# A two-layer transformer kernel: a router of half the operations with GpSimd held off, weights packed by chunk, the value bias of layer 0 moved, and a new order

## The chip, the cores and the metric

One Trainium2 chip, eight cores. Every core runs the same program on its own two of the 16 sequences, and no core talks to another. The metric is the device time of the slowest core in microseconds. An engine's name is given as in the profile: PE is TensorE (PEld its weight load), DVE is VectorE, ACT is ScalarE, POOL is GpSimd, SP issues transfers.

## The reference

Per sequence (256 tokens of 128 channels), all in fp32:

```
x0 = x;  n = layernorm(x)
x  = x0 + attention0(n)          # 16 heads of 64, causal, q k v and output with bias
        + routed(n)              # 4 experts, the best 2 of each token by softmax of n @ router_w + router_b;
                                 # each expert is an attention (16 heads of 8) over its own tokens
n  = layernorm(x)
x  = x + attention1(n)           # 16 heads of 64, causal, scores through 50 * tanh(s / 50)
       + ffn1(n)                 # 128 -> 512, h + amp * sin(theta + 0.1 h), relu, -> 128
```

## The kernel before

The program is one list of steps written out by hand (`ORDER`). Each word is `sequence:step:index`. Each engine walks the whole list in this order and does its own part of each step, so the list sets the order on all engines at once; semaphores join the parts. The steps that matter here:

- `Na`, `N0`, `T0`: variance, normalised x, its transpose. `xt_hi` and `xt_lo` are the two halves of x at reduced width. A product is three matmuls: hi by hi, hi by lo, lo by hi.
- `W:chunk`: a chunk of weights is split in the same way. ACT copies the raw chunk to `hi` (L755), then DVE (L1059) or POOL (L921, for `ffn_qk`, `ffn_v`, `l0_v`, `l0_qk2`, `l0_qk3`) subtracts to get `lo`.
- `RL`: router logits on PE (L475, 4 columns wide), DVE brings them out of PSUM in three linked operations, ACT takes the exponential `ex`. `RO`: function `route` on DVE, 25 operations that all lie in one queue: softmax, rank of each expert, and the tables `chosen`, `barred` and `shares`. `RQ`, `RK`, `RW` are PE's products of these tables (L515, L520) and wait for `routes_ready`, which the last operation of `route` signals.
- `Aq`, `Ak`, `Av`, `As`, `Ae`, `At`, `Ao`: layer-0 attention by pair of heads p (`Av`: value blocks; L539 and L475 on PE; `Av` leaves PSUM on DVE at L1103, with the bias row added). `Aq` and `Ak` are made for both sequences at once. `As` scores (PE L563, DVE L1117), `Ae` exponential (ACT L802, four activations), then DVE L1124 and POOL L931; `At` transposes (L574; one head leaves by ACT, one by DVE), `Ao` output (L584).
- `Fp`, `Fv`, `Fm`, `Fn`, `Fs`, `Fo`: routed attention by group g. `Fp`: q and k of a group; the k leaves PSUM by DVE at L1158. `Fm`: maxima (DVE L1175), `Fs`: scores and exponential (L663, ACT L876), `Fo`: sums and outputs (L687), of which DVE takes a 512-wide reciprocal (L1183) and POOL weighs the result (L962).
- `X1`, `T1`, `Cp`, `Cv`, `Cs`, `Co`, `Ct`: residual and layer 1. `Hp`, `Hs`, `Hr`: its feed-forward part (`Hs` holds the sine, for which ACT loads another table and then loads the first again). `X2`, `X3`: the end.

Most products of PE go to a ring of four PSUM banks (`PROJ`), scores to a ring of two pairs (`SCORES`). PE waits until the engine that empties a bank has read its last user, so an operation that is late on DVE stops PE at a step that has nothing else to do with it. The raw chunks of layer-0 weights lie in `probs_f` and `at`, the 768 KB bias row of the values in `y`; `l1_v` is loaded over it once the last `Av` has been read.

Of the kernel before, what the change touches and what calls it, by code (L numbers as in the profile page):

```python
# [84 lines left out]
1:Ae:3 0:W:l1_v 0:Fo:0 0:Ae:3 1:RO 0:Fs:1:0 0:Aq:4 0:Ao:2 0:Fs:1:1 0:Fp:3 0:Ak:4 0:Aq:5 0:Fm:2:0 1:At:3 1:Ao:2 0:As:4
0:At:3 1:RQ 1:As:4 0:Ae:4 0:As:5 1:Ae:4 0:Aq:6 0:Fn:2 0:Ao:3 1:Ao:3 0:Fm:3:1 0:Ak:6 0:At:4 1:At:4 1:As:5 0:As:6 0:Ak:7
0:Ae:5 1:Ae:5 1:Ao:4 0:Ao:4 1:SB 0:Fm:3:0 0:Ae:6 0:Fo:1 0:Fs:2:0 1:Fp:0 0:Aq:7 0:At:5 0:Fs:2:1 0:Fn:3 1:At:5 1:RK
0:As:7 1:As:6 0:Ae:7 0:Fo:2 0:Fs:3:0 0:Ao:5 0:At:6 1:Fm:0:0 1:Ao:5 1:Fp:1 0:At:7 0:Fs:3:1 0:Ao:6 1:RW 0:Ao:7 1:Fm:0:1
0:LV 0:Fo:3 0:W:l1_qk0 1:Ae:6 1:As:7 0:W:l1_qk1 0:X1 1:Ae:7 1:Fn:0 0:W:l1_qk2 1:At:6 1:Fs:0:0 1:WB 0:T1 0:W:l1_qk3
1:Ao:6 1:Fs:0:1 1:At:7 0:Cp:1 0:Cv:1 1:Fm:1:0 1:Fp:2 0:Cv:2 0:Cs:1 0:Cp:0 1:Fm:1:1 0:Hc 0:Cv:3 0:Cv:0 0:Cs:0 1:Fn:1  # L90
1:Fm:2:0 1:Fo:0 1:Fs:1:0 0:Co:1 0:Cp:2 1:Fs:1:1 1:Fp:3 0:Cp:5 0:Cs:2 0:Cp:3 1:Fm:2:1 0:Co:0 0:Cs:3 1:Fn:2 1:Fm:3:1
1:Fo:1 1:Fs:2:0 0:Ct:0 0:Co:3 1:Fs:2:1 0:Cp:4 0:Co:2 1:Fm:3:0 1:Fo:2 1:Fn:3 0:Cs:5 1:Ao:7 1:Fs:3:0 0:Ct:1 0:Cp:6
0:Cp:7 1:Fs:3:1 0:Co:5 0:Cs:4 1:Fo:3 1:X1 0:Cs:6 0:Co:4 0:Hp:0 1:T1 0:Hp:1 0:Ct:2 0:Cs:7 0:Co:6 1:Cp:0 1:Cp:1 1:Cv:2
1:Cv:3 1:Hp:1 1:Hp:0 1:Cv:1 1:Cs:1 1:Cs:0 1:Cv:0 1:Cp:3 1:Cp:2 0:Co:7 1:Cp:5 0:Hs 1:Co:1 1:Cs:3 1:Cs:2 1:Hr 1:Co:0
# [114 lines left out]
def blocks(nc, x, w_rt, w_ffn, w_l0, w_l1, w_ff1, w_out0, w_out1, w_o, w_ff2, cols, bias_v, b_o, rows_b, consts,  # L209
           out):  # L210
    with ExitStack() as ctx:
# [106 lines left out]
        def by_query(j, p):  # L318
# [423 lines left out]
        def _(act):  # L742
# [4 lines left out]
            def run(j, s):  # L747
                kind = s[0]
                if kind == "W":
# [153 lines left out]
        def _(pool):  # L903
            weighings = [0]

            def run(j, s):
# [4 lines left out]
                elif kind in ("SB", "T1"):  # L911
# [4 lines left out]
                    nc.gpsimd.tensor_tensor(x1[:, j, :, :], x1[:, j, :, :], b, ALU.add).then_inc(biased, 1)  # L916
                elif kind == "W" and s[1] in LO_BY_POOL:
# [68 lines left out]
        def _(dve):  # L986
# [32 lines left out]
            def route(j):  # L1019
# [329 lines left out]
```

## Time and profile before

| | |
|---|---|
| median of 3 runs | 257.44 us (255.90 to 257.68) |
| the profiled execution | 257.19 us |
| its span on the slowest core (core 2) | 255.3 us |
| spans of the eight cores | 247.3 to 255.3 us |
| PE busy on core 2 | 233.5 us (91%), 1962 matmuls |
| DVE, ACT, POOL busy on core 2 | 179.4, 148.8, 90.5 us (70%, 58%, 35%) |

The span runs from the first to the last instruction of a core; 1.9 us lie around it. Matmuls are pipelined and overlap, so PE's durations are read from start to start. The granted clock is 1.00 where PE has its full 2.4 GHz and 0.50 where it has 1.2 GHz.

### The profile page before, as it was taken

How to read it: one execution, taken by the hardware profiler on the slowest of the kernel's cores; microseconds unless marked ns; L12 is line 12 of the kernel's file. 1: busy time of each engine (PE TensorE's matmuls, PEld its weight loads, DVE VectorE, ACT ScalarE, POOL GpSimd, SP SyncE). 2: the span in 40 equal slices, each digit the busy share in tenths (PEclk: the TensorE clock that was granted, in tenths of full speed). 3: DMA queues.
4: the chain of work that ended last, by engine and by line, in shares of the span. 5: the costliest groups of instructions: out<-in, count | busy, mean ns of one | idle time of the engine just before them, and what ended most of it. 6: DMA issues, size and time to landing. Idle time of an engine off the chain costs nothing.

```text
span 255.3 us, 5541 instructions; the slowest of 8 cores (247.3 to 255.3 us)
## 1 busy us (share of the span) xinstructions
PE 233.5 (91%) x1962; PEld 166.9 (65%) x1962; DVE 179.4 (70%) x449; ACT 148.8 (58%) x322; POOL 90.5 (35%) x138
## 2 busy tenths in 40 slices
PE   0868999999958999999999999999999999979995
PEld 0646776765345774645595756747465997979995
DVE  6797598799997599585865798685926287783121
ACT  2353858777760895965548753636272177996500
POOL 4460759062490318736065413403040430121100
PEclk9995699999995999999999999999999999999999
DMA  6990000200000000000500000000000120000001
GB/s 127 254 320 26 3 1 0 85 1 4 0 3 0 1 3 1 3 0 3 167 0 1 3 0 3 0 4 0 3 0 3 35 89 3 0 3 0 5 0 41
DMA packets 5194, 7.60 MB, mean 30 GB/s; under 512 B 672, under 2 KB 3888, under 8 KB 5168
## 3 DMA queue, kind: packets, MB, share of 16 engines
q1 hardware_dynamic: 4864, 7.21, 9.5%
q8 instruction: 16, 0.26, 0.4%
q10 hardware_dynamic: 304, 0.04, 0.1%
q14 instruction: 10, 0.08, 0.1%
HBM read 6.99 MB, written 0.26 MB: 28 GB/s over the span
## 4 chain that ended last, share of the span: by engine, by line
PE 75%; DVE 15%; issue 4%; ACT 3%; DMA 2%; POOL 0%; SPq 0%; DVEq 0%; ACTq 0%
PE ps L475 13%; PE ps L687 10%; PE ps L663 6%; PE ps L563 5%; PE ps L584 5%; PE ps L609 5%; PE ps L574 4%; PE ps L597 4%; PE ps L696 3%; PE ps L647 3%; DVE chosen L1043 2%; PE ps L539 2%; PE ps L611 2%; PE ps L726 2%; PE ps L705 2%
## 5 line engine op out<-in xcount | busy, mean ns | idle before, releaser
L876 ACT ACTIVATE probs_f<-ps 128x1024 f32<-128x1024 f32 x32 | 31.0, 1022 | 24.4 <-PE ps L666 24.4
L1175 DVE TENSOR_REDUCE chosen<-ps 128x4 fp32r<-128x1024 f32 x32 | 37.7, 1221 | 6.9 <-PE ps L654 6.7
L931 POOL TENSOR_SCALAR probs_a<-probs_a,over_q 128x128 f32<-128x128 f32 x64 | 27.2, 445 | 36.4 <-DVE over_q L1124 36.4
L802 ACT ACTIVATE probs_a<-probs_a,nmax_q 128x128 f32<-128x128 f32 x64 | 28.2, 446 | 3.8 <-DVE nmax_q L1117 3.8
L1183 DVE RECIPROCAL of<-ps 128x512 f32<-128x512 f32 x8 | 26.8, 3347 | 2.0 <-PE ps L687 2.0
L937 POOL TENSOR_SCALAR_AFFINE_SELECT probs_a<-probs_a 128x512 f32<-128x512 f32 x16 | 10.5, 654 | 42.7 <-ACT probs_a L846 42.7
L962 POOL TENSOR_TENSOR of<-of,w_bc 128x512 f32<-128x512 f32 x8 | 10.6, 1320 | 39.5 <-DVE of L1186 39.5
L843 ACT ACTIVATE probs_a<-ps 128x768 f32<-128x768 f32 x16 | 12.9, 809 | 17.1 <-PE ps L597 17.0
L1117 DVE CUSTOM_DVE_ANT_0 probs_a<-ps,later 128x128 f32<-128x128 f32 x64 | 18.7, 353 | 3.8 <-PE ps L563 3.8
L609 PE MATMUL ps<-v,probs_a 128*128 128x128 f32 x128 | 20.2, 280 | 0.0
L663 PE MATMUL ps<-qs,kf 32*128 32x512 f32 x128 | 18.2, 638 | 1.4 <-issue 1.3
L574 PE MATMUL ps<-ident,probs_a 128*128 128x128 f32 x96 | 14.8, 293 | 3.9 <-DVE kf L1158 3.9
L609 PEld LDWEIGHTS ps<-v,probs_a 128*128 128x128 f32 x128 | 16.8, 191 | 1.7 <-issue 1.1
L574 PEld LDWEIGHTS ps<-ident,probs_a 128*128 128x128 f32 x96 | 11.2, 148 | 7.3 <-DVE kf L1158 4.1
L687 PE MATMUL ps<-probs_f,ones 128*32 128x512 f32 x128 | 15.4, 598 | 0.0
L563 PE MATMUL ps<-qk 64*128 64x128 f32 (+1 forms) x128 | 15.2, 374 | 0.1
L687 PE MATMUL ps<-probs_f,vf 128*32 128x512 f32 x128 | 15.2, 592 | 0.0
L949 POOL TENSOR_TENSOR qs_r<-qf,sel_bc 128x512 fp32r<-128x512 f32 x8 | 10.2, 1273 | 13.6 <-ACT qf L856 13.6
L1143 DVE RECIPROCAL ra<-ps 128x4 f32<-128x4 f32 x16 | 2.9, 181 | 16.8 <-PE ps L611 16.7
L584 PE MATMUL ps<-by_key,v 128*64 128x256 f32 (+1 forms) x128 | 14.2, 349 | 0.4 <-DVE by_key L1133 0.4
L1097 DVE COPY qk<-ps 128x512 f32<-128x512 f32 x16 | 10.6, 686 | 4.7 <-PE ps L475 4.6
L846 ACT ACTIVATE probs_a<-probs_a 128x768 f32<-128x768 f32 x16 | 13.5, 845 | 0.5
(189 smaller groups left out, 575.4 us busy)
## 6 DMA issues: line engine op xcount, KB each, us to landing
probs_f<-in_w_l SPq DMA_DIRECT2D x4, 256.0 KB, 10.8
v<-in_w_l SPq DMA_DIRECT2D x4, 256.0 KB, 3.9
y<-in_bias_v SPq DMA_DIRECT2D x1, 768.0 KB, 12.0
probs_f<-in_w_l SPq DMA_DIRECT2D x1, 512.0 KB, 6.7
at<-in_w_ffn SPq DMA_DIRECT2D x1, 512.0 KB, 8.0
y<-in_w_ff SPq DMA_DIRECT2D x2, 256.0 KB, 7.5
wout<-in_w_out SPq DMA_DIRECT2D x1, 512.0 KB, 10.6
y<-in_w_l SPq DMA_DIRECT2D x1, 512.0 KB, 3.7
```

The source lines that it names most:

```text
L475: mm = pe.matmul(o, a, b, start=(n == 0), stop=(n == 2))
L563: mm = pe.matmul(o[:, e, a:a + b], q[r, a:a + P], k[r, 0:b], start=True, stop=True)
L574: mm = pe.transpose(proj(j, r)[:, c], pp[:, e, c], ident)
L584: mm = pe.matmul(o[DH * e:DH * (e + 1), kb * P:SEQ], v[:, j, kb, 2 * p + e, 0:DH], kt[:, e, 0:2 * P] if kb == 0 else kt[:, e, 2 * P:3 * P] ...
L609: mm = pe.matmul(oo, pp[:, qb, e, :], v_window(j, 0, 2 * p + e), start=True, stop=(qb == 0))
L663: pe.matmul(bank[h], kf[tile[h], j, buf, c], qs[tile[h], j, buf, :], start=True, stop=False)
L687: mm = pe.matmul(proj(j, r)[HROWS * h:HROWS * (h + 1), :], lhs, probs_f[:, h, kb * SLOTS:(kb + 1) * SLOTS], start=(kb == 0), stop=(kb == 1))
L802: ins = nc.scalar.activation(pp[:, e, c], pp[:, e, c], ACT.Exp, scale=-1.0, bias=nmax_q[:, b, e, qb:qb + 1], accum_out=sums_q[:, b, e, qb: ...
L876: nc.scalar.activation(probs_f[:, 2 * n:2 * n + 2, s[2] * SLOTS:(s[2] + 1) * SLOTS], scores(j, r), ACT.Exp, scale=ROUTED_SCALE).then_inc(f ...
L931: ins = nc.gpsimd.tensor_scalar(pp[:, e, c], pp[:, e, c], over_q[:, b, e, qb:qb + 1], 1.0, ALU.mult, ALU.mult)
L1175: nc.vector.tensor_reduce(top[:, 2 * n:2 * n + 2, :, EXPERTS:AUX].rearrange("p h c o -> p h (c o)"), scores(j, r).rearrange("p a (b c) -> ...
L1183: nc.vector.reciprocal(of[:], proj(j, sums)).then_inc(freed(j, sums), 1)
```

## The change

Six edits.

1. `route` has 13 operations where it had 25: the two token blocks are compared in one operation each, the four copies of a table that stood in four operations are written by one with a broadcast input, and `shares` takes one operation with a comparison and a product.
2. POOL gets a wait for `routes_ready` at each `RO`, so that it does nothing that stands behind `RO` in the list until the tables are made.
3. `w_ffn`, `w_l0` and `w_l1` come from the host as chunks, each contiguous; the raw copies in SBUF change their layout with them.
4. The layer-0 value bias is no longer added to the values. It is a column per pair in `col` and is added by ACT when `Ao` leaves PSUM (the rows of the probabilities sum to 1). `Av` leaves PSUM as a plain copy: blocks 0 and 2 on DVE, blocks 1 and 3 on ACT. The bias row that is loaded shrinks from 768 to 256 KB.
5. With `y` free, `l1_v` is loaded at the end of the first transfers, without a wait.
6. The list has a new order. It has the same steps.

```diff
-0:Na 1:Na 0:N0 0:BQ 0:W:rt 1:N0 0:T0 0:W:l0_qk0 1:T0 0:W:l0_v 0:RL 0:RO 0:Aq:0 0:Ak:0 0:W:ffn_qk 0:K 0:Aq:1 0:W:ffn_v
+0:Na 1:Na 0:N0 1:N0 0:W:rt 0:T0 0:BQ 0:W:l0_qk0 1:T0 0:W:l0_v 0:K 0:RL 0:Ak:1 0:Aq:0 0:Aq:1 0:RO 0:W:ffn_qk 0:Ak:0
...
+V_BY_SCALAR = (1, 3)
...
-            load("bias_v", y[:].rearrange("p j g c -> p (j g c)")[:, 0:1536], bias_v)
             load_chunk("ffn_v")
+            load("bias_vf", b_vf, bias_vf)
...
+            load_chunk("l1_v")
             for j, s in PROGRAM:
-                if s == ("W", "l1_v"):
-
-                    for i in range(BATCH):
-                        for n in range(4):
-                            read(sp, i, ("Av", n))
-                    load_chunk("l1_v")
...
-                    nc.scalar.activation(at[:, j, s[1], :], proj(j, s)[:, 0:SEQ], ACT.Copy).then_inc(freed(j, s), 1)
-                elif kind == "Cv":
+                    nc.scalar.activation(at[:, j, s[1], :], proj(j, s)[:, 0:SEQ], ACT.Identity, bias=column("v0", s[1])
+                                         ).then_inc(freed(j, s), 1)
+                elif kind in ("Av", "Cv") and (kind == "Cv" or s[1] in V_BY_SCALAR):
...
+                elif kind == "RO":
+
+                    pool.wait_ge(routes_ready, ROUTED[j, ("RL",)])
...
-                for b in range(BLKS):
-                    mine = pr[:, b, :].rearrange("p (e o) -> p e o", o=1).to_broadcast([P, EXPERTS, EXPERTS])
-                    other = pr[:, b, :].rearrange("p (o e) -> p o e", o=1).to_broadcast([P, EXPERTS, EXPERTS])
-                    nc.vector.tensor_tensor(less[:, b, :, :], mine, other, ALU.is_lt)
-                    ins = nc.vector.tensor_tensor(same[:, b, :, :], mine, other, ALU.is_equal)
-                link(ins)
+                mine = pr[:].rearrange("p b (e o) -> p b e o", o=1).to_broadcast([P, BLKS, EXPERTS, EXPERTS])
+                other = pr[:].rearrange("p b (o e) -> p b o e", o=1).to_broadcast([P, BLKS, EXPERTS, EXPERTS])
+                nc.vector.tensor_tensor(less[:], mine, other, ALU.is_lt)
+                link(nc.vector.tensor_tensor(same[:], mine, other, ALU.is_equal))
...
+                ranks = rank[:].rearrange("p b (o e) -> p b o e", o=1).to_broadcast([P, BLKS, GH, EXPERTS])
                 for c in range(2):
-                    mine = slice(c * BLKS, (c + 1) * BLKS)
-                    for h in range(GH):
-                        r = slice(HROWS * h, HROWS * h + EXPERTS)
-                        nc.vector.tensor_scalar(chosen[:, j, mine, r], rank[:], float(c), -1.0, ALU.is_equal, ALU.mult)
-                    ins = nc.vector.tensor_scalar(shares[:, :, c, :], rank[:], float(c), None, ALU.is_equal)
...
+                    to = chosen[:, j, c * BLKS:(c + 1) * BLKS, :].rearrange("p b (h r) -> p b h r", h=GH)[:, :, :, 0:EXPERTS]
+                    nc.vector.tensor_scalar(to, ranks, float(c), -1.0, ALU.is_equal, ALU.mult)
...
                 for c in range(2):
-                    ins = nc.vector.tensor_tensor(shares[:, :, c, :], shares[:, :, c, :], pr[:], ALU.mult)
+                    ins = nc.vector.scalar_tensor_tensor(out=shares[:, :, c, :], in0=rank[:], scalar=float(c), in1=pr[:],
+                                                         op0=ALU.is_equal, op1=ALU.mult)
```

**First place, PE, from the router logits of sequence 0 to its first routing table (L515 before, L512 in the changed file; lines of the changed file are shifted).** Before, two products of keys and queries for pair 0 and 1 (L539, 12 matmuls) and two score steps stand ahead of it (`cst_r` is the negated identity):

```order
L539 MATMUL ps<-xt_hi,w_l_hi 128x512
L539 MATMUL ps<-xt_lo,w_l_hi 128x512
L539 MATMUL ps<-xt_hi,w_l_lo 128x512
L563 MATMUL ps<-qk 128x128 x2
L563 MATMUL ps<-qk 128x256 x2
L563 MATMUL ps<-qk 128x128 x2
L563 MATMUL ps<-qk 128x256 x2
L515 MATMUL ps<-cst_r,chosen 128x128 x4
```

Now the same 12 matmuls stand there, and then three value products of three matmuls each (the last two are shown, each of which is L472):

```order
L472 MATMUL ps<-w_l_hi,xt_hi 128x512
L472 MATMUL ps<-w_l_hi,xt_lo 128x512
L472 MATMUL ps<-w_l_lo,xt_hi 128x512
L472 MATMUL ps<-w_l_hi,xt_hi 128x512
L472 MATMUL ps<-w_l_hi,xt_lo 128x512
L472 MATMUL ps<-w_l_lo,xt_hi 128x512
L512 MATMUL ps<-cst_r,chosen 128x128 x4
L560 MATMUL ps<-qk 128x128 x2
L560 MATMUL ps<-qk 128x256 x2
```

The score steps have moved behind the table, three value products ahead of it.

**Second place, DVE, around `route` of sequence 1.** Before, it stands behind the 512-wide reciprocal of `Fo`, and the `kf` copy that frees a bank of PE's stands behind it:

```order
L1183 RECIPROCAL of<-ps 128x512
L1186 TENSOR_TENSOR of<-ps,of 128x512
L1124 RECIPROCAL over_q<-sums_q 128x4
L1022 TENSOR_REDUCE r<-ex 128x2
L1023 RECIPROCAL r<-r 128x2
L1024 TENSOR_TENSOR pr<-ex,r 128x8
...
L1048 TENSOR_SCALAR max_r<-rank 128x2x4 x4
L1050 TENSOR_TENSOR shares<-shares,pr 128x2x4 x2
L1158 TENSOR_SCALAR kf<-ps,col 128x256
```

Now it stands right behind the logits of sequence 1, earlier in the list, ahead of the first `Fo`:

```order
L1072 TENSOR_TENSOR lg<-ps,col 128x8
L1075 TENSOR_REDUCE r<-lg 128x2
L1076 TENSOR_TENSOR lg<-lg,r 128x8
L1129 COPY by_key<-ps 128x384
L1026 TENSOR_REDUCE r<-ex 128x2
...
L1046 TENSOR_SCALAR max_r<-rank 128x8x4
L1048 SCALAR_TENSOR_TENSOR shares<-rank,pr 128x2x4 x2
L1088 TENSOR_SCALAR qk<-ps,col 128x512
L1154 TENSOR_SCALAR kf<-ps,col 128x256
```

What moved is the whole second routing, away from the reciprocal.

**Third place, POOL, from the first weight split on, with its waits.** The three subtractions stand as before, and the second now waits for the tables of sequence 0:

```order
L925 TENSOR_TENSOR w_l_lo<-probs_f,w_l_hi 128x1024 [waits w_hi]
L925 TENSOR_TENSOR w_ffn_lo<-at,w_ffn_hi 128x1024 [waits w_hi,routes_ready]
L925 TENSOR_TENSOR w_ffn_lo<-at,w_ffn_hi 128x512 [waits w_hi]
L917 TENSOR_TENSOR x<-x,b_rows 128x256 [waits loaded_rows,xn_ready]
L953 TENSOR_TENSOR qs_r<-qf,sel_bc 128x512 [waits proj_free3,qf_ready]
```

Nothing moved in this row of POOL; the wait is what is new, and everything from `w_ffn_lo` on stands behind it.

## Rows read from the trace of the kernel before

**Rows 1.** Span in us and mean granted PE clock of two cores.
```profile
core 0: 247.3 us, clock 0.993
...
core 2: 255.3 us, clock 0.966
```
**Rows 2.** Waits of PE, core 2: line, waited for, us in total, times, longest.
```profile
PE ps L574 <- DVE kf L1158: 3.9, 1, 3.9
PE ps L515 <- DVE shares L1050: 2.7, 1, 2.7
PE ps L619 <- DVE an L1145: 1.4, 1, 1.4
```
**Rows 3.** Timeline of DVE, core 2, first routing: start, us, line, operation.
```profile
10.48 2.13 DVE L1077 TENSOR_TENSOR lg<-lg,r 128x8 f32<-128x8 f32 x1
12.88 0.16 DVE L1022 TENSOR_REDUCE r<-ex 128x2 f32<-128x8 f32 x1 [0.28 <-ACT ex L767]
...
14.40 0.19 DVE L1035 TENSOR_REDUCE rank<-less 128x8 f32<-128x32 f32 x1
...
14.99 2.58 DVE L1043 TENSOR_SCALAR chosen<-rank 128x8 fp32r<-128x8 f32 x4
17.49 1.24 DVE L1044 TENSOR_SCALAR shares<-rank 128x8 f32<-128x8 f32 x1
```
**Rows 4.** Timeline of POOL, core 2, the same stretch.
```profile
10.21 2.38 POOL L921 TENSOR_TENSOR w_l_lo<-probs_f,w_l_hi 128x1024 fp32r<-128x1024 f32 x1 [3.19 <-ACT w_l_hi L755]
15.03 3.68 POOL L921 TENSOR_TENSOR w_ffn_lo<-at,w_ffn_hi 128x1024 fp32r<-128x1024 f32 x2 [2.44 <-ACT w_ffn_hi L755]
```
**Rows 5.** Timeline of PE, core 2: first table, and a later product.
```profile
14.31 0.63 PE L539 MATMUL ps<-xt_lo,w_l_hi 128*128 128x512 f32 x1
14.74 0.63 PE L539 MATMUL ps<-xt_hi,w_l_lo 128*128 128x512 f32 x1
...
19.92 1.09 PE L515 MATMUL ps<-cst_r,chosen 128*128 128x128 f32 x4 [2.71 <-DVE shares L1050]
...
29.68 0.40 PE L539 MATMUL ps<-xt_hi,w_l_hi 128*128 128x512 f32 x1
```
**Rows 6.** Timeline of PE, core 0: the same two instructions.
```profile
17.43 0.63 PE L515 MATMUL ps<-cst_r,chosen 128*128 128x128 f32 x4 [1.71 <-DVE shares L1050]
...
22.89 0.39 PE L539 MATMUL ps<-xt_hi,w_l_hi 128*128 128x512 f32 x1
```
**Rows 7.** Busy time by stretch, core 2; behind POOL the granted clock.
```profile
19.90:29.70 9.80, 9.78 (x33) 6.94 (x34) 6.99 (x32) 6.32 (x22) 2.58 (x3) 0.51 0.02 6
...
77.90:84.00 6.10, 6.10 (x31) 4.29 (x31) 4.40 (x12) 0.88 (x2) 0.00 (x0) 0.50 0.00 0
...
30.00:40.00 10.00, 10.00 (x95) 7.67 (x94) 8.54 (x17) 6.76 (x18) 6.84 (x11) 1.00 0.00 1
```
**Rows 8.** The same for core 0, one stretch.
```profile
70.00:77.90 7.90, 6.80 (x47) 4.87 (x48) 6.19 (x28) 2.66 (x10) 0.00 (x0) 0.78 0.00 1
```
**Rows 9.** The chain that ended last, core 2, second routing: start, us, what.
```profile
66.00 3.36 DVE of L1183
...
73.40 3.01 DVE chosen L1043 x4
...
77.42 0.40 DVE kf L1158
```
**Rows 10.** Timeline of ACT, core 2: first and last of eight `Ae` activations.
```profile
25.89 0.40 ACT L802 ACTIVATE probs_a<-probs_a,nmax_q 128x128 f32<-128x128 f32 x1
...
29.30 0.19 ACT L802 ACTIVATION_READ_ACCUMULATOR probs_a<-probs_a,nmax_q 128x1 f32 x1
```
**Rows 11.** The chain that ended last, core 2, at the sines.
```profile
219.05 1.28 ACT L889
...
222.97 2.85 DVE probs_f L1222 x7
```
**Rows 12.** Groups by line, core 0: busy us, mean ns of one.
```profile
L1103 DVE TENSOR_TENSOR v<-ps,y 128x512 f32<-128x512 f32 x8 | 5.3, 684 | 0.0
```

More of the change, by code:

```diff
@@ L85 @@
[L85 to L94, printed above, removed]
@@ L325, in blocks @@
         loaded = {n: sem("loaded_" + n) for n in (
-            "x0", "x1", "spread", "col", "rt", "ffn_qk", "ffn_v", "l0_v", "bias_v", "rows", "b_o", "wout0", "wo", "wout1",
+            "x0", "x1", "spread", "col", "rt", "ffn_qk", "ffn_v", "l0_v", "bias_vf", "rows", "b_o", "wout0", "wo", "wout1",
             "wff2", "ff1", "l1_v", *(f"l{l}_qk{n}" for l in (0, 1) for n in range(4)))}
@@ L425, in load_chunk @@
             def load_chunk(name):
-                _, part, src, dst = CHUNKS[name]
-                load(name, dst, part(src))
+                _, _, src, dst = CHUNKS[name]
+                load(name, dst, src)
             for j in range(BATCH):
@@ L754, in run @@
                             full(act, i, product)
-                    nc.scalar.activation(part(W[w][0]), raw, ACT.Copy).then_inc(w_hi, 1)
+                    hi = part(W[w][0])
+                    nc.scalar.activation(hi, like(raw, hi), ACT.Copy).then_inc(w_hi, 1)
                 elif kind == "K":
@@ L959, in run @@
                         for i in range(BATCH):
-                            for value in [("Av", n) for n in range(4)] + [("Fv", 0), ("Fv", 1)]:
-                                read(pool, i, value)
+                            for b in range(BLKS):
+                                read(pool, i, ("Fv", b))
                     nc.gpsimd.tensor_tensor(of[:], of[:], w_bc[:, j, :], ALU.mult).then_inc(weighed, 1)
@@ L1097, in run @@
                     nc.vector.tensor_copy(qk[:, QK1.bank(j, s), :], proj(j, s)).then_inc(freed(j, s), 1)
-                elif kind == "Av":
+                elif kind == "Av" and s[1] not in V_BY_SCALAR:
                     b, half = s[1] // 2, s[1] % 2
                     full(dve, j, s)
-                    dve.wait_ge(loaded["bias_v"], 16)
-                    bias = b_v0[:, 512 * half:512 * (half + 1)]
-                    nc.vector.tensor_tensor(v[:, j, b, 8 * half:8 * half + 8, 0:DH],
-                                            *(a.rearrange("p (h d) -> p h d", h=8) for a in (proj(j, s), bias)),
-                                            ALU.add).then_inc(freed(j, s), 1)
+                    nc.vector.tensor_copy(v[:, j, b, 8 * half:8 * half + 8, 0:DH], proj(j, s).rearrange("p (h d) -> p h d", h=8)
+                                          ).then_inc(freed(j, s), 1)
                 elif kind == "As":
@@ L1314, in experts_b, with by_pairs @@
         return b.reshape(EXPERTS, HEADS, HE).transpose(1, 0, 2).reshape(-1)
+    def by_pairs(w):
+        return w.reshape(D, 2, 4, HEADS * DH // 4).transpose(2, 0, 1, 3).reshape(4, D, HEADS * DH // 2)
     arrays = {
@@ L1318 @@
         "w_rt": i["L0_ffn_router_w"],
-        "w_ffn": np.concatenate([experts_in(i["L0_ffn_w" + n]) for n in "qkv"], axis=1),
-        "w_l0": qkv.transpose(0, 2, 1, 3).reshape(D, 3 * HEADS * DH),
-        "w_l1": np.concatenate([i["L1_attn_W" + n].T for n in "qkv"], axis=1),
+        "w_ffn_qk": np.concatenate([experts_in(i["L0_ffn_w" + n]) for n in "qk"], axis=1),
+        "w_ffn_v": experts_in(i["L0_ffn_wv"]),
+        "w_l0_qk": by_pairs(qkv[:, :, 0:2, :].transpose(0, 2, 1, 3)),
+        "w_l0_v": qkv[:, :, 2, :].reshape(D, HEADS * DH),
+        "w_l1_qk": by_pairs(np.stack([i["L1_attn_W" + n].T for n in "qk"], axis=1)),
+        "w_l1_v": i["L1_attn_Wv"].T,
         "w_ff1": i["L1_ffn_W1"],
```

70 lines of the change are left out of this document (41 added, 29 removed).

## The prediction, made before the changed kernel ran

> **What bounds the kernel now.** I read the spans of the cores first, then PE's waits, then the timelines around the two longest, then the busy time by stretch.
>
> PE is busy for 233.5 of 255.3 us on the slowest core, so the time is PE's work, at the clock that it is granted, plus PE's waits. Apart from the start (waiting for x) three waits are long [rows 2]: 3.9 us at a transpose, for the `kf` copy at L1158; 2.7 us at the first routing table, for `shares`; 1.4 us at `Ct` near the end, for DVE. Together they are 8.0 us. But core 0, with the same program, ends 8.0 us earlier than core 2 [rows 1], and its wait at the first table is only 1.0 us shorter [rows 5, 6]. Most of the rest is the clock. On core 2 the stretch behind the first table, from 19.9 to 29.7 us, runs at 0.51 of full speed [rows 7]. The same instructions take 29.68 - 19.92 = 9.76 us there [rows 5] and 22.89 - 17.43 = 5.46 us on core 0 [rows 6], where PE had waited for 1.7 us and no fall followed. Behind the 3.9 us wait the clock is at 0.50 again from 77.9 to 84.0 us [rows 7], and core 0 has 0.78 from 70.0 to 77.9 [rows 8]. So a long wait of PE is paid twice: as the wait, and again in what follows at 1.2 GHz.
>
> Why DVE is late at both places stands in its rows. In the first routing the ten operations up to `rank` take 14.59 - 12.88 = 1.7 us, but one logit operation on 8 columns stands there for 2.13 us, one of `shares` for 1.24, and four `chosen` for 2.58 [rows 3]. All three fall into POOL's subtractions of weights, 10.21 to 12.59 and 15.03 to 18.71 us [rows 4]. In the second, the reciprocal of `Fo` (3.36 us) and then four `chosen` in 3.01 us stand ahead of the `kf` copy [rows 9].
>
> **The change, part by part**, against core 2's own 255.3 us.
>
> 1. *Routing.* 13 operations for 25: eight up to `rank` where ten stood, and five behind it where fifteen stood. At the 0.17 us of the unblocked ones that is 1.4 + 0.9 = 2.3 us at most. POOL cannot start `ffn_qk` before the tables are made, so the 2.58 and 1.24 us are gone. What stays is the collision with `l0_v`'s subtraction, which is ahead of the hold: routing cannot really begin before 12.6 us, and ACT's exponential puts it at 12.9. With 0.7 us for the `Ak:1` copy, which now stands ahead of it on DVE (nearest row: `Av`'s 684 ns [rows 12]), the tables are ready at 12.9 + 0.7 + 2.3 = 15.9 us, where it was 19.8.
>
> 2. *First table.* PE has the same 12 matmuls, spaced by 0.43 us, until 14.74 + 0.43 = 15.2 us [rows 5], and then three value products, 9 matmuls: 3.9 us at 1.2 GHz, half of that at 2.4. So it reaches the table at 17.1 to 19.1 us, later than 15.9. The wait goes: **-2.7**. The score steps that stood ahead of the table are only moved.
>
> 3. *The clock behind it.* Without the wait I expect core 2 to run this stretch as core 0 does: 9.76 - 5.46 = **-4.3**.
>
> 4. *Second routing.* It no longer stands behind the 3.36 us reciprocal, and POOL cannot start the `qs` products of `Fp` in it, so the `kf` copy has 2.3 us of routing ahead of it. The 3.9 us go. What is late next is the first table of sequence 1. PE now needs it 30 matmuls after the logits (At 6, Aq 3, Fs 12, Ak 3, Fp 6); at PE's mean of 233.5 / 1962 = 0.12 us these are 3.6 us. DVE needs three linked logit operations (0.5 us), ACT's exponential behind up to 1.8 us of other activations, and 2.3 us of routing: 4.6 us. Bounds: 0 to 1.5 us; I leave 0.5, since part of ACT's work ends before the logits do. **-3.9 + 0.5**.
>
> 5. *The clock behind that.* 6.10 us at 0.50 [rows 7] become half: **-3.0**.
>
> 6. *End.* Before, a `Ct` waits for DVE, which is in the 2.85 us of seven products behind the sines, and they behind ACT's table load at 219.05 us [rows 11]. Now both `Co` steps that the next `Ct` needs stand ahead of `Hs`, and 50 matmuls (two `Cs` 16, `Cp` 6, `Ct` 4, two `Co` 24), some 6 us, come before PE asks for anything that DVE makes behind it; from 219.05 to the last product at 225.82 there are 6.8 us, of which ACT can start the first part early. I take two thirds of the 1.4 us: **-0.9**.
>
> 7. *Value bias.* An `Av` leaves DVE in 684 ns [rows 12]; four of eight move to ACT. A plain copy out of PSUM has the same 512 columns and I cost it the same; the column bias comes with an activation that ran anyway. DVE is relieved of 4 x 0.68 = 2.7 us, ACT loaded with about as much, spread over PE's work. Nothing on the path by itself; without that cover it is up to 2.7 us.
>
> 8. *Transfers.* 512 KB of bias leave the front of the queue, `ffn_v` comes sooner, which nobody on the path waits for, and the packed chunks move the same bytes. `l1_v` at the end of the first burst takes the place of those 512 KB. Zero; I bound it by 1 us either way, as the 1.0 us by which the wait at the first table differs between two cores is the only mark that transfers leave on PE after its start.
>
> 9. *The crowded stretch.* The new order has six `Ae`, four `As` and four `Fm` within 208 matmuls between the third score step and the first `Fs` (22 to 25 us of PE); the old one had two of each within 160. An `Ae` takes ACT (29.49 - 25.89) / 2 = 1.8 us [rows 10]. Four more are 7.2 us, or 3.1 in 10, on top of a load of 6.76 in 10 us [rows 7]: ACT has then as much to do as PE, DVE nearly, and only the lead that PE's slow start leaves them. Bounds: nothing, or what that lead does not cover, some 4 us (the 2.5 us of PE's cold 12 matmuls is the lead at least). I take **+1.5**.
>
> A rule of the Trainium skill bears on this part (page "SBUF — State Buffer", section "Who interferes with whom"): a DVE operation with two SBUF inputs and a GpSimd operation that reads SBUF share a port; the first to start keeps it for its whole length, and the other stands still. The rows agree: the 2.13 us of DVE end when POOL's 2.38 us do [rows 3, 4]. By this rule the hold only moves the collision: DVE's split of `l0_qk1` comes just when POOL is let go and would stand for up to 2.4 us, so the sum would be some 1.4 us higher.
>
> Sum: -2.7 - 4.3 - 3.4 - 3.0 - 0.9 + 1.5 = -12.8, a span of 242.5. A check from core 0, which never had the first fall: 247.3 - 1.7 - 3.9 - 1.7 (0.22 x 7.9 us) - 0.9 + 0.5 + 1.5 = 241.1. With the 1.9 us around the span these are 244.4 and 243.0. The profiled execution (257.19) lies with the median of the three (257.44), so nothing is shifted for that. **I predict 244.0 us.**
>
> **The rivals.**
>
> - *The clock still falls once* (0.17). A wait of some 2.5 us in the crowded stretch or at the table of sequence 1 brings its fall. For: these steps are the tightest, and 2.7 us were enough on core 2. Against: 1.7 were not on core 0. Price: 2.5 + 4.3, less the 2.0 counted: 244.0 + 4.8 = 249 us.
> - *The hold comes too late to do what it says* (0.10). POOL's operations ahead of `RO` still lie in both routings: `l0_v` in the first, the four `Ae` scalings in the second. Against: the first is counted above. Each routing is then some 2.4 us longer; the first is covered, the second is a 2.4 us wait: 246.4 us.
> - *DVE or ACT becomes the bound over the whole first third* (0.07). The order then gives back both waits and what follows the second: 255.3 - 4.3 + 1.9 = 253 us, up to 256: no change, or nearly.
> - *Slower* (0.05). PE is kept waiting in pieces through the crowded stretch and never gets its full clock there: 22 us of work take 44, 244.0 + 22 = 266 us. It breaks even at 27 us spent at 1.2 GHz, half of them lost (257.4 - 244.0 = 13.4 us), and is slower by one per cent from 32. Against: from 30 to 40 us of the old trace the clock is 1.00, though DVE and ACT are busy for 8.5 and 6.8 us of ten [rows 7].
>
> The forecast itself has 0.61.
>
> **How the numbers follow.** Its own range is 241 to 247: with all gains and nothing given back it is 255.3 - 14.8 + 1.9 = 242.4, less the 1 us of item 8; with 4 us in item 9 it is near 247. The first two rivals reach to 250.5. From 240 to 250.5 I leave out the last two and a few hundredths. One per cent, about what a measurement of this kernel can tell from no change, is 2.6 us. Faster than 254.9 are the forecast, the first two rivals and a little of the third, 0.90; within one per cent 0.05; slower 0.05.
>
> **What would show it.** PE's waits at the first table and at transposes under 1 us each; the granted clock at 1.00 from about 15 us on, on every core, so that all spans lie within some 2 us, where 8.0 lay between them; `route` in 2 to 3 us both times, with no `chosen` over 0.3 us, but one logit or `pr` operation of about 2 us in the first, under `l0_v`; POOL idle until `shares` ends. Wrong would be: a new wait of PE for ACT or DVE between 22 and 45 us, a stretch at 0.50 behind it, or a stop at `Ct` near the end as long as before.

## The result, and the profile after

The changed kernel takes 242.55 us (median of 4 runs, 241.35 to 243.51) where the kernel before takes 257.17 beside it: a ratio of 0.9445, 95% interval 0.9368 to 0.9521. Measured a second time it was 0.9441 (0.9391 to 0.9491). The prediction was 244.0 us, 240 to 250.5. Ratios leave out executions in which one die ran over 1% longer at a lower clock, by far the longest being one of 281.82 us of the kernel before and one of 275.73 us of the changed one; the profiled 257.19 us is of that kind too (252.8 against 248.9 us, medians of a die), but its core 2, from which most rows are read, lies on the shorter die.

Spans and mean granted clock of the changed kernel, as in [rows 1]:

```profile
core 0: 239.3 us, clock 0.999
...
core 2: 239.9 us, clock 0.999
...
core 7: 238.7 us, clock 1.000
```

The eight spans lie within 1.2 us of each other, where 8.0 lay between them. All waits of PE on core 2 over 0.2 us, as in [rows 2]:

```profile
PE ps L499 <- DVE xn L1019: 6.5, 1, 6.5
PE ps L660 <- issue: 1.9, 3, 1.0
PE ps L606 <- POOL probs_a L941: 1.1, 1, 1.1
PE ps L472 <- DVE xt_lo L1067: 0.7, 2, 0.4
PE ps L560 <- DVE chosen L1171: 0.6, 2, 0.4
PE ps L560 <- ACT probs_f L877: 0.4, 1, 0.4
```

The three long waits are gone; the 6.5 us are the start, as before. One of 1.1 us is new. Core 2's busy time by stretch, to be laid beside [rows 7]: the clock is 1.00 in both stretches that were at 0.5, and the first holds 83 groups of matmuls where it held 33. DVE and ACT are nearly full from 30 to 40 us.

```profile
19.90:29.70 9.80, 9.80 (x83) 7.14 (x83) 8.49 (x25) 8.35 (x27) 6.71 (x12) 1.00 0.01 3
30.00:40.00 10.00, 10.00 (x103) 7.23 (x99) 9.85 (x28) 9.56 (x35) 7.50 (x12) 1.00 0.01 2
77.90:84.00 6.10, 5.72 (x54) 2.33 (x46) 6.07 (x6) 3.10 (x9) 2.41 (x7) 1.00 0.00 0
```

The first routing on DVE, core 2, as in [rows 3], and ahead of it the logit operation that stood there for 2.13 us before:

```profile
10.08 0.17 DVE L1076 TENSOR_TENSOR lg<-lg,r 128x8 f32<-128x8 f32 x1
...
11.84 0.15 DVE L1026 TENSOR_REDUCE r<-ex 128x2 f32<-128x8 f32 x1
12.02 0.17 DVE L1027 RECIPROCAL r<-r 128x2 f32<-128x2 f32 x1
12.22 0.47 DVE L1028 TENSOR_TENSOR pr<-ex,r 128x8 f32<-128x8 f32 x1
...
13.74 0.27 DVE L1044 TENSOR_SCALAR chosen<-rank 128x32 fp32r<-128x32 f32 x2
...
14.00 0.24 DVE L1048 SCALAR_TENSOR_TENSOR shares<-rank,pr 128x8 f32<-128x8 f32 x2
```

POOL beside it, as in [rows 4], and the ACT copy that POOL's second subtraction waits for:

```profile
10.30 2.38 POOL L925 TENSOR_TENSOR w_l_lo<-probs_f,w_l_hi 128x1024 fp32r<-128x1024 f32 x1 [3.82 <-ACT w_l_hi L753]
15.51 2.39 POOL L925 TENSOR_TENSOR w_ffn_lo<-at,w_ffn_hi 128x1024 fp32r<-128x1024 f32 x1 [2.83 <-ACT w_ffn_hi L753]
```
```profile
14.31 1.05 ACT L753 ACTIVATE w_ffn_hi<-at 128x1024 fp32r<-128x1024 f32 x1
```

And PE, as in [rows 5]. Its products start 0.43 us apart until 14.34 and 0.23 apart from there:

```profile
13.92 0.58 PE L536 MATMUL ps<-xt_lo,w_l_hi 128*128 128x512 f32 x1
14.34 0.39 PE L536 MATMUL ps<-xt_hi,w_l_lo 128*128 128x512 f32 x1
14.56 0.40 PE L472 MATMUL ps<-w_l_hi,xt_hi 128*128 128x512 f32 x1
...
16.67 0.56 PE L512 MATMUL ps<-cst_r,chosen 128*128 128x128 f32 x4
```

The tables are ready at 14.24 us and PE comes for them at 16.67. The second routing, DVE and then PE, to be laid beside [rows 9]: 2.1 us of routing, and 0.7 us to spare.

```profile
45.28 0.16 DVE L1026 TENSOR_REDUCE r<-ex 128x2 f32<-128x8 f32 x1 [0.18 <-ACT ex L765]
...
47.13 0.24 DVE L1048 SCALAR_TENSOR_TENSOR shares<-rank,pr 128x8 f32<-128x8 f32 x2
```
```profile
48.06 0.56 PE L512 MATMUL ps<-cst_r,chosen 128*128 128x128 f32 x4
```

Where the 15.4 us of core 2's span went: PE's idle time fell from 21.8 to 15.0 us (-6.8), and its busy time from 233.5 to 224.9 (-8.6). Nearly all of the second part is the clock, (1 - 0.966) x 255.3 = 8.7 us before and 0.2 now. More than half of the gain is the same work done at the full clock.

### The profile page after: what moved, and what is told of

Read it like the earlier page. It is cut to its first block, busy times and chain, and to the rows that moved or that the text cites. A ratio compares the mean times of both kernels' runs of the same rounds, so it can differ in the third digit from the quotient of the medians.

```text
span 239.9 us, 5489 instructions; the slowest of 8 cores (238.7 to 239.9 us)
## 1 busy us (share of the span) xinstructions
PE 224.9 (94%) x1962; PEld 162.0 (68%) x1962; DVE 165.1 (69%) x419; ACT 151.2 (63%) x326; POOL 90.5 (38%) x138
## 4 chain that ended last, share of the span: by engine, by line
PE 80%; DVE 6%; issue 5%; ACT 5%; POOL 2%; DMA 1%; DVEq 0%; ACTq 0%; POOLq 0%
PE ps L472 14%; PE ps L684 11%; PE ps L660 7%; PE ps L560 5%; PE ps L606 5%; PE ps L536 5%; PE ps L571 4%; PE ps L594 4%; PE ps L581 4%; PE ps L644 3%; PE ps L608 2%; PE ps L723 2%; PE ps L693 2%; PE ps L663 2%; DVE chosen L1171 1%
## 5 line engine op out<-in xcount | busy, mean ns | idle before, releaser
L941 POOL TENSOR_SCALAR_AFFINE_SELECT probs_a<-probs_a 128x512 f32<-128x512 f32 x16 | 10.7, 669 | 43.8 <-ACT probs_a L847 43.8
L831 ACT ACTIVATE at<-ps 128x512 f32<-128x512 f32 x8 | 4.7, 589 | 19.9 <-PE ps L616 19.9
L684 PE MATMUL ps<-probs_f,ones 128*32 128x512 f32 x128 | 15.4, 598 | 0.0
L684 PE MATMUL ps<-probs_f,vf 128*32 128x512 f32 x128 | 15.2, 592 | 0.0
L560 PE MATMUL ps<-qk 64*128 64x128 f32 (+1 forms) x128 | 14.3, 347 | 1.0 <-DVE chosen L1171 0.6
L844 ACT ACTIVATE probs_a<-ps 128x768 f32<-128x768 f32 x16 | 12.9, 806 | 2.9 <-PE ps L594 2.8
L571 PE MATMUL ps<-ident,probs_a 128*128 128x128 f32 x96 | 13.6, 279 | 0.0
L594 PE MATMUL ps<-qk 64*128 64x256 f32 (+1 forms) x128 | 13.2, 340 | 0.0
L663 PE MATMUL ps<-max_r,bar_r 5*128 5x512 f32 x64 | 13.2, 791 | 0.0
```

The costliest lines, as they stand in the source:

```text
L560: mm = pe.matmul(o[:, e, a:a + b], q[r, a:a + P], k[r, 0:b], start=True, stop=True)
L571: mm = pe.transpose(proj(j, r)[:, c], pp[:, e, c], ident)
L594: mm = pe.matmul(oo[:, e, :], kq[r, SEQ + kb * P:SEQ + (kb + 1) * P], kq[r, kb * P:SEQ], start=True, stop=True)
L684: mm = pe.matmul(proj(j, r)[HROWS * h:HROWS * (h + 1), :], lhs, probs_f[:, h, kb * SLOTS:(kb + 1) * SLOTS], start=(kb == 0), stop=(kb == 1))
```

## Experiments

All ratios are to the kernel before, measured beside each run; 0.01 is 2.6 us. The kernel before took 0.9 us longer beside the second four runs (from "the short route alone" to "DVE made late") than beside the first four, so gains of different runs are compared by their ratios. The table shows how the edits stand to each other (us, ratio). "Old" and "new" packing stand for the packed weights, the value bias and the early `l1_v` together, which no run takes apart; no run has the new order with the old packing.

| | long route, no hold | long route, hold | short route, no hold | short route, hold |
|---|---|---|---|---|
| old order, old packing | 257.2, 1 | 247.6, 0.958 | 250.3, 0.970 | 245.2, 0.955 |
| old order, new packing | | | | 244.5, 0.951 |
| new order, new packing | 246.4, 0.956 | | 243.6, 0.948 | 242.55, 0.945 |

### The hold taken out of the changed kernel

```diff
-                elif kind == "RO":
-                    pool.wait_ge(routes_ready, ROUTED[j, ("RL",)])
```

> The changed kernel without POOL's wait at RO; all else stays. Theory A (the hold is idle): in the changed kernel ACT makes w_ffn_hi from 14.31 to 15.36 us, and the tables are ready at 14.24, so POOL could not start the ffn_qk subtraction inside the routing anyway; in the second routing POOL's qs products wait for ACT's qf. Then no new wait and 242.5 us, within 0.5 %. Theory B (the hold is what frees the routing): chosen and shares stretch again by 2.1 + 1.1 us, the tables are ready at 17.5 or later where PE asks at 16.7, a wait of about 1 us, and with it on some cores the clock: 243.5 to 248 us.

243.61 us, ratio 0.9475 (0.9438 to 0.9511). PE has no new wait. Theory A holds: in the new order POOL's wait costs and saves nothing that these runs can tell. Without it POOL's subtraction starts at 15.69 us on core 2, when ACT has made `w_ffn_hi`, and the tables were ready at 15.19; on no core does it meet the routing. But the hold is not idle everywhere. In the profiled execution of the changed kernel it is what releases POOL on core 1, where `w_ffn_hi` was ready at 15.03 us and the tables at 16.15:

```profile
16.23 2.38 POOL L925 TENSOR_TENSOR w_ffn_lo<-at,w_ffn_hi 128x1024 fp32r<-128x1024 f32 x1 [1.64 <-DVE shares L1048]
```

The 1.06 us between the medians lie within what the runs of one kernel differ by. In the profiled execution three cores end 2.5 us later than the rest. Core 3 and core 0 in the same 5 us:

```profile
97.00:102.00 5.00, 5.00 (x44) 1.82 (x47) 3.19 (x7) 5.00 (x22) 2.71 (x7) 0.66 0.00 0
```
```profile
97.00:102.00 5.00, 5.00 (x54) 1.48 (x46) 4.79 (x5) 4.47 (x19) 3.25 (x8) 1.00 0.01 3
```

The longest waits in the 15 us ahead of it on core 3 are 0.38 and 0.20 us. So the clock falls here without a long wait. It costs 0.34 x 5 = 1.7 us. The other 0.9 us core 3 had lost long before: it came to the first table at 17.75 us where core 0 came at 16.86, because its products went on starting 0.43 us apart until 15.73, and those of core 0 until 13.56.

### The old route and no hold, in the new order

The diff of `route` is undone, and the hold with it; the new packing, the moved bias and the early `l1_v` stay.

> The changed kernel with the old route of 25 operations and no hold: order, packing and value bias stay. Theory A (recorded steps 1 and 2): up to rank two more operations, then fifteen for five, of which POOL's ffn_qk subtraction at 15.4 us catches the last: tables ready at about 16.5 to 19 us, PE asks at 16.7, so a wait of 0 to 2.5 us and, where it is long, a fall of the clock worth some 4 us; second routing 2.2 us longer against a slack of 0.7 us, so 1.5 us of wait: 244 to 250 us. Theory B (the order alone makes the gain): no wait over 0.5 us, 242.5 to 243.5 us.

246.36 us, ratio 0.9557 (0.95 to 0.9613). PE waits 0.8 to 1.7 us at the first table on four cores (0, 3, 4 and 7) and not at all on the other four; at the second it waits 0.3 to 0.4 us where 1.5 were expected. Theory A, in the lower part of its range: a group of the last operations still meets POOL's subtraction, which starts at 16.07 us on core 3:

```profile
15.69 0.16 DVE L1045 TENSOR_SCALAR shares<-rank 128x8 f32<-128x8 f32 x1
15.88 2.60 DVE L1049 TENSOR_SCALAR max_r<-rank 128x8 fp32r<-128x8 f32 x4
```

New order and new packing remove 11.4 of the 14.3 us (by the ratios) without the router's edits. Packing alone was not run without the short route and the hold; beside them it is worth some 0.8 us (two runs down), so most of the 11.4 is likely to be the order's.

### The short route and the hold, in the old order

> The kernel before with the short route and the hold, old order, old packing and old value bias. Theory A (recorded step 4: the second wait goes because the routing has left its place behind the 3.36 us reciprocal, so the order is needed for it): the first wait and its clock go (-2.7 -4.3), the second wait of 3.9 us stays in good part, and with it the clock: about 249 to 250 us. Theory B (length of the routing is all): before, it took from 70.08 to 77.33 us; with 2.3 us the kf copy starts at 72.5 us, where PE asks at 74.0, so that wait goes too, with its clock: 257.2 - 2.7 - 4.3 - 3.9 - 3.0 = 243.3 us, and the order is worth 1 us, the stop at Ct.

245.2 us, ratio 0.9545 (0.9504 to 0.9585). The first wait is gone, the wait for `kf` is 0.6 us, and the clock is 1.00. The waits of core 0, and the routing of core 2:

```profile
PE ps L619 <- DVE an L1143: 1.5, 1, 1.5
...
PE ps L574 <- DVE kf L1156: 0.6, 1, 0.6
```
```profile
63.50 1.03 DVE L1027 TENSOR_TENSOR pr<-ex,r 128x8 f32<-128x8 f32 x1
...
67.01 0.23 DVE L1047 SCALAR_TENSOR_TENSOR shares<-rank,pr 128x8 f32<-128x8 f32 x2
```

This is theory B in its mechanism; its time, 243.3 us, was 1.9 too low. The routing did not have to leave its place behind the reciprocal for the long wait to go. But in that place it still takes 4.1 us (63.13 to 67.24) where it takes 2.1 in the new one: POOL's operations that stand ahead of `RO` are not held, `pr` stands for 1.03 us beside one of them, and 0.6 us of wait are left.

### The changed kernel in the old order

```diff
-0:Na 1:Na 0:N0 1:N0 0:W:rt 0:T0 0:BQ 0:W:l0_qk0 1:T0 0:W:l0_v 0:K 0:RL 0:Ak:1 0:Aq:0 0:Aq:1 0:RO 0:W:ffn_qk 0:Ak:0
+0:Na 1:Na 0:N0 0:BQ 0:W:rt 1:N0 0:T0 0:W:l0_qk0 1:T0 0:W:l0_v 0:RL 0:RO 0:Aq:0 0:Ak:0 0:W:ffn_qk 0:K 0:Aq:1 0:W:ffn_v
...
```

> The changed kernel with the old order; router, hold, packing, value bias and the early l1_v stay. Theory A (order needed for the second wait): 248 to 250 us. Theory B (length of the routing is all): 243 us, with the wait at Ct of 1.4 us as in the kernel before and the waits at the first table and at the transpose under 0.5 us. The difference to the run before it is the price of packing and value bias: 0 within 1 us.

244.47 us, ratio 0.9513 (0.9473 to 0.9553). The waits are 1.3 to 1.4 us at `Ct` and 0.6 to 0.7 for `kf`. Theory B again, 1.5 us above its figure. The new order is worth 1.8 us on top of the rest by the ratios; the intervals overlap, but all four executions (244.33 to 244.84) lie above all eight of the changed kernel that enter its two ratios (241.35 to 243.96). Packing with the value bias gives 0.7 us against the run before it (0.8 by the ratios), which the overlapping intervals don't settle.

### The short route alone, and the hold alone, in the old order

> The kernel before with the short route alone: no hold, old order. Theory A (the hold adds nothing, because ACT's copies gate POOL): routing from 12.9 to 15.2 us, POOL's ffn_qk subtraction not before 15.0; PE asks at 17.2. In the second routing it can meet POOL's scalings once. 245.2 us as with the hold, within 1 us. Theory B (the hold is needed beside the short route): one of the five last operations stretches by 2.4 us in the second routing, the wait for kf is 2 to 3 us and the clock falls behind it: 249 to 251 us.

250.34 us, ratio 0.9704 (0.9622 to 0.9785). Theory B, right in mechanism and size. The first routing keeps clear of POOL's `ffn_qk` subtraction without the hold (its tables are ready at 14.46 us on core 2, the subtraction starts at 14.58; only core 1 waits for them, 0.6 us). The second meets POOL. DVE, core 2:

```profile
66.44 1.32 DVE L1042 TENSOR_SCALAR max_r<-rank 128x32 fp32r<-128x32 f32 x1
67.67 1.36 DVE L1044 SCALAR_TENSOR_TENSOR shares<-rank,pr 128x8 f32<-128x8 f32 x2
68.96 0.47 DVE L1153 TENSOR_SCALAR kf<-ps,col 128x256 f32<-128x256 f32 x1
```

and POOL beside them:

```profile
66.46 1.26 POOL L949 TENSOR_TENSOR qs_r<-qf,sel_bc 128x512 fp32r<-128x512 f32 x1
67.68 1.26 POOL L949 TENSOR_TENSOR qs<-qf,sel_bc 128x512 f32<-128x512 f32 x1
```

PE waits 2.9 us for `kf`, the clock from 70 to 75 us is 0.66 to 0.69 on six cores and 0.50 on two, and every core has a mean of 0.985 to 0.993. With the hold (two runs up) the two operations take 0.17 and 0.23 us and the wait is 0.6.

> The kernel before with the hold alone: route keeps its 25 operations. Theory A (the stretching by POOL made the length of routing, not the number of operations): 25 operations with nothing beside them take 3.2 us; tables of the first at 16.1 to 16.8 us where PE asks at 17.2, and in the second the 2.6 us that four chosen were stretched by go, so a wait of up to 1.3 us is left for kf: 244.5 to 247 us. Theory B (the number of operations counts): a wait of 1 us or more at both places, and one fall of the clock: 249 to 252 us.

247.62 us, ratio 0.9584 (0.9522 to 0.9645). The `kf` wait is 1.6 us on every core, nothing is left at the first table, and six of eight cores have a clock of 0.992 or 0.993, four of which (2, 4, 5 and 7) lost it around that wait.

```profile
PE ps L574 <- DVE kf L1161: 1.6, 1, 1.6
```

Theory A: the median lies 0.6 us above its range, the time by the ratio (246.5 us) inside it. So one wait in POOL's queue, which adds no work, gives 10.7 of the 14.3 us by the ratios (9.6 by the medians).

### DVE made late on purpose

```diff
+                if j == 0:
+                    for _ in range(3):
+                        link(nc.vector.reciprocal(of[:, 0:2 * P], xn[:, 0, :, :].rearrange("p b c -> p (b c)")))
```

> The changed kernel, with three linked reciprocals of 256 columns (1.7 us each, half of the 3.35 us of 512) in the first routing ahead of shares; their result is not used. Tables at 14.24 + 5.1 = 19.3 us, PE asks at 16.7 (15.6 on the earliest core): PE waits 2.6 to 3.7 us. Theory A (a long wait is paid twice): the clock falls behind it as on core 2 of the kernel before, 4.3 us more: 249 to 250.5 us. Theory B (only the wait is paid; the clock of before fell for another reason): 245 to 246.2 us.

251.1 us, ratio 0.9723 (0.9663 to 0.9784): 7.2 us by the ratios above the changed kernel (8.4 to 8.6 by the medians), for waits of 2.7 to 4.1 us. The spans tell more than the median:

```profile
core 4: 244.0 us, clock 1.000
core 5: 249.2 us, clock 0.971
```

Core 4 waited for 2.7 us and keeps its clock. Core 7 waited for 2.9, and its clock stays at 1.00 from 20 to 30 us. Core 1 (3.0 us) falls to 0.5 behind its wait and loses 3.4 us of clock from 20 to 30 us; cores 0 and 3 both waited for 3.4 and lose 1.7 and 3.4. Core 5 (4.1 us) loses 5 us there, and 1.7 us more through a second fall at 105 to 110 us. The wait is always paid, the clock only on some cores, and the time is that of the slowest core. Theory A holds for the kernel (the median is 0.6 us above its range, the time by the ratio, 249.7 us, inside), not for each core.

The same with two reciprocals in the second routing (`j == 1`):

> The changed kernel, with two such linked reciprocals in the second routing. Tables at 47.37 + 3.4 = 50.8 us, PE asks at 48.06: PE waits 2.7 us. Theory A (paid twice): 242.5 + 2.7 + 3 to 4.3 = 248.2 to 249.5 us. Theory B (the wait alone): 245.2 us.

247.26 us, ratio 0.9572 (0.9511 to 0.9633). PE waits 2.9 us, and every core has a clock of 0.986 to 0.993.

```profile
PE ps L512 <- DVE shares L1051: 2.9, 1, 2.9
```

By the ratios that is 3.3 us, by the medians 4.6 to 4.7. It lies between the two theories. The clock itself takes 1.7 us at a mean of 0.993 and 3.4 us at 0.986 ((1 - clock) x span), behind the same wait on all eight cores.

### How much room the crowded stretch has

> The changed kernel once more, unaltered, as the measure for the three runs beside it on the same chip: 242.5 us, within 1 us.

243.04 us, ratio 0.9441 (0.9391 to 0.9491); the median of the four executions in the ratio is 242.70 (242.27 to 243.96).

```diff
-V_BY_SCALAR = (1, 3)
+V_BY_SCALAR = ()
```

> The changed kernel with all value blocks leaving PSUM on DVE (V_BY_SCALAR empty). DVE has 4 x 0.68 = 2.7 us more, all of it before 40 us, where it is busy for 8.7 and then 9.85 us of ten; ACT has 2.4 us less. Theory A (recorded item 7: nothing on the path; the new order has slack enough): 242.5 us, within 0.7. Theory B (the crowded stretch has no slack left, recorded item 9): waits of PE for DVE between 22 and 45 us, 2 to 2.7 us together: 244.5 to 245.2 us, more if the clock falls.

245.06 us (242.87 to 245.78), ratio 0.9524 (0.9471 to 0.9576). Waits of 0.2 to 0.4 us appear between 27 and 34 us, 0.9 us in all on core 0, where the changed kernel has none, and core 0's clock falls behind them:

```profile
33.00:40.00 7.00, 6.56 (x49) 4.41 (x47) 5.59 (x21) 4.42 (x14) 5.51 (x10) 0.76 0.00 0
```

It leans to theory B, 2.1 us by the ratios, but the intervals overlap. The waits are 0.9 us and not 2 to 2.7, and only 0.2 of them is put down to DVE in the profile, though DVE is busy without a break from 25 to 35 us. Two cores (0 and 6) fall here, and core 1 has the same waits and keeps its clock. That DVE's load is what costs the time is likely, not shown.

```diff
-V_BY_SCALAR = (1, 3)
+V_BY_SCALAR = (0, 1, 2, 3)
```

> The mirror of the run before: all value blocks leave PSUM on ACT, which gets 4 x 0.6 = 2.4 us more and is busy for 8.65 and 9.56 us of ten between 20 and 40 us. Theory A (slack): 242.5 us, within 0.7. Theory B (no slack): PE waits for ACT, 244.5 to 245 us.

242.71 us, ratio 0.9452 (0.9407 to 0.9496): theory A. PE has one more wait, 0.5 us, and the time does not move. ACT has this room; that DVE lacks it is what the run before points to.

### Work for PE ahead of x

```diff
+            pe.wait_ge(warm, 1)
+            for _ in range(10):
+                pe.matmul(ps[:, SCORE_BANKS[0], :], qs_r[:, 0, 0, 0:P], qs_r[:, 0, 0, :], start=True, stop=True)
```

> The changed kernel with ten matmuls of 512 columns on PE ahead of everything, on a tile that POOL fills with ones first; their result is not used. They lie in the 6.5 us in which PE waits for x. In the changed kernel the products from 9.5 to 14.3 us start 0.43 us apart, later ones 0.23. If the engine's rate then depends on what it did before, the twelve products take 2.8 us in place of 5.1: PE is 2.3 us ahead. Theory A (slack): the first table is ready at 14.24 us, just when PE asks, and the gain stays: 240.2 to 241 us. Theory B (recorded item 9: the slow start is the lead that hides DVE and ACT in the crowded stretch): the 2.3 us come back as waits before 45 us: 242 to 243 us.

242.42 us, ratio 0.9447 (0.9402 to 0.9491), not to be told from no change. The time is in theory B's range, but neither theory was put to the test, since the fast rate did not last. PE, core 0:

```profile
8.16 0.24 PE L473 MATMUL ps<-w_rt_hi,xt_hi 128*128 128x4 f32 x1 [0.17 <-DVE xt_lo L1072]
...
9.51 0.40 PE L537 MATMUL ps<-xt_lo,w_l_hi 128*128 128x512 f32 x1
9.74 0.48 PE L537 MATMUL ps<-xt_hi,w_l_lo 128*128 128x512 f32 x1
10.02 0.63 PE L537 MATMUL ps<-xt_hi,w_l_hi 128*128 128x512 f32 x1
```

The ten matmuls did bring the fast rate (0.24 us for a router product, 0.35 without them). But between 6 and 9 us PE has only a few small products and four waits, and from 10.02 the starts are 0.43 us apart again. PE reaches the first table at 15.72 us on core 0, 0.8 us sooner than in the changed kernel, but over the eight cores it comes at 15.4 to 17.3 us where it came at 15.6 to 17.1. What the slow start hides is left open.

## Why the prediction was right

The time was 1.5 us under the prediction and inside its range. The sum was 12.8 us against 15.4 in the span of core 2. By its steps:

1. *Routing.* The stretch under `l0_v` was sized at about 2 us and came out at 0.47 on `pr` on core 2; over the eight cores it is 0.47 to 1.98 (core 0, where the last logit operation has it). On core 2 the last logit operation (10.08 us) was through before POOL's subtraction began (10.30), so the exponential was ready sooner, and routing began at 11.84 us behind the `Ak:1` copy, where the working has 12.9 + 0.7. The tables were ready at 14.24, not 15.9. The old route has 26 operations, ten and sixteen, not 25; the sum does not use the difference. The reason given for the missing 2.58 and 1.24 us was wrong: in the new order the hold is idle on core 2, since ACT makes `w_ffn_hi` at 14.31 to 15.36 us, behind the tables, and without the hold the time does not change by more than the runs differ.
2. *First table.* Right: 2.7 us gone. PE came at 16.67, before the 17.1 of the working, mostly because its products began at 9.50 us where they began at 9.90 before.
3. *Clock behind it.* Right in mechanism, with 4.3 us for a fall that core 2 no longer has. The late-table run shows that its size is a matter of the core: none for waits of 2.7 and 2.9 us, 1.7 and 3.4 us for two of 3.4, and 5 us for 4.1.
4. *Second routing.* 3.9 us gone and 0 of the 0.5 left. The step that failed is its reason. It put the gain first on the new place ahead of the reciprocal. In the old place the short route with the hold leaves 0.6 us. What counts there is that POOL's `qs` products stay out (2.9 us without the hold), which the step named beside it, and the shorter route (1.6 us with the hold alone). The new place takes off the last 0.6.
5. *Clock behind that.* Right: 1.00 from 77.9 to 84 us. Steps 3 and 5 together were put at 7.3 us, and the clock gave 8.5 on core 2, which also had 0.96 from 240 us to its end, about 0.6 us, that no step counted.
6. *End.* The stop at `Ct` went (1.4 us), but the delay of ACT's table load came out at another place, for `probs_a`, 1.1 us on core 2 and 0.7 on most others. The term of 0.9 should have been 0.3 to 0.7. The chain of the changed kernel, core 2:

```profile
211.06 1.28 ACT L844
...
214.11 1.08 POOL probs_a L941
...
215.44 0.68 PE ps L606 x4
```

7. *Value bias.* Nothing on the path, as said. The working missed one cost. The activation with the column bias (`Identity`) takes 472 ns where the plain `Copy` took 381, x 16 = 1.5 us of ACT. Groups by line, core 0, of before and then of after (a copy out of PSUM is 684 ns on DVE as in [rows 12], and 596 on ACT):

```profile
L820 ACT ACTIVATE at<-ps 128x256 f32<-128x256 f32 x16 | 5.8, 381 | 8.1 <-PE ps L584 8.1
```
```profile
L819 ACT ACTIVATE at<-ps,col 128x256 f32<-128x256 f32 x16 | 7.3, 472 | 3.0 <-PE ps L581 3.0
L826 ACT ACTIVATE v<-ps 128x512 f32<-128x512 f32 x12 | 7.1, 596 | 1.8 <-PE ps L472 1.7
L1100 DVE COPY v<-ps 128x512 f32<-128x512 f32 x4 | 2.7, 684 | 1.2 <-PE ps L472 1.2
```

8. *Transfers.* Within its bound: 0.7 us between the third and fourth run, value bias included, not resolved.
9. *Crowded stretch.* The mis-sized term, 1.5 us for 0: no wait over 0.2 us between 20 and 45 us. But DVE was at 9.85 of ten, and in the run with 2.7 us more on it the time rose by 2.1 (intervals overlap). So the room left on DVE was probably under 2.7 us.

Of the rivals, "the hold comes too late to do what it says" described the first routing (there the hold does nothing on most cores), at no price, and in the old order the second, at 0.6 us. "The clock still falls once" happened to no core of the profiled execution; in two of the four, those of 243.43 and 243.51 us, one core has a mean of 0.993, some 1.7 us. The rival's price of 4.8 us never came.

DVE's split of `l0_qk1` starts at 17.48 us, while POOL's subtraction is under way until 17.90, and takes 0.98 us where such a split takes 0.69. A rule of the Trainium skill (page "SBUF — State Buffer", section "Who interferes with whom") holds that whichever engine starts first keeps the shared port for its whole instruction; by that rule I had put up to 2.4 us here. The trace agrees with the rule (the split, begun 0.4 us before the subtraction ends, takes 0.3 us more; and `pr`, begun at 12.22 us under the first subtraction, ends at 12.69 where that one ends at 12.68) and not with the size, because the split arrived when POOL was nearly done.

## What to carry to other kernels

When several edits aim at one wait, run each alone. By the ratios, the hold alone removes 10.7 us, the short route alone 7.6, the new order with the new packing 11.4, and all together 14.3; so a part's worth depends on what stands beside it. The hold, worth most in the old order, does nothing that can be told in the new one. Price a wait of TensorE of some 3 us by the core that ends last, with the stretch at half clock behind it, and look first at what makes short DVE operations long: in this kernel one wait in GpSimd's queue was enough for 10.7 us and adds no work.

## What was not expected of the hardware

- The clock's fall does not follow from the length of the wait alone. In the kernel before, core 3 waited as long as core 2 [rows 2] and did not fall:

```profile
PE ps L515 <- DVE shares L1050: 2.7, 1, 2.7
```
```profile
core 3: 249.1 us, clock 0.993
```

  Its clock from 20 to 30 us is 1.00, against 0.51 on core 2 [rows 7]. Core 1 waited for 2.2 us and core 0 for 1.7, and neither fell, but core 7 waited for 1.75 (behind a stop of 0.53) and did: its clock is 0.50 from 20.5 to 27 us. So the bound that the prediction drew between the 1.7 us of core 0 and the 2.7 of core 2 is none. In the run with the late first table, 2.7 and 2.9 us left the clock alone and 3.0 did not; with the hold alone, a wait of 1.6 us went with a fall on four of eight cores. The Trainium skill (page "TensorE: Matmul & The Clock Gate", section "What's actually happening") says that the gate's watch runs free of the kernel, so that the place of a change varies from run to run. The trace agrees with it in kind: on the eight cores of the changed kernel the products stop starting 0.43 us apart at anything from 12.4 to 15.2 us.
- A fall can come with no wait over 0.4 us ahead of it: at 97 to 102 us in the run without the hold, 1.7 us on three cores. The changed kernel shows it too: core 1 in its second profile, 0.66 in the same stretch, has 242.2 us where the others have 238.8 to 240.3. Why it comes there is open.
- The granted clock does not show the slow start. It reads 1.00 from 0 to 15 us on core 2 in both kernels, while in the changed one 512-column products start 0.43 us apart up to 14.3, and 0.23 apart behind. With the ten early matmuls, on core 0, the same products stand in a stretch (10 to 14 us) that reads 0.58.
